# Another order of the engines' pieces in the last mixture of experts of a vision tower

### What is the reference?

```python
def _L1_ffn_ref(x, gate_w, gate_b, W1, b1, W2, b2):
    ...
    logits = xf @ gate_w + gate_b
    probs = jax.nn.softmax(logits, axis=-1)
    top2_vals, top2_idx = jax.lax.top_k(probs, 2)
    cw = jnp.zeros((N, Ee), dtype=xf.dtype).at[jnp.arange(N)[:, None], top2_idx].add(top2_vals)

    def step(acc, params):
        w1, bb1, w2, bb2, we = params
        h = jax.nn.gelu(xf @ w1 + bb1, approximate=False)
        y = h @ w2 + bb2
        return (acc + we[:, None] * y, None)
...
    h = h + _L1_attn_ref(_layernorm(h, axis=-1), ...)
    h = h + _L1_ffn_ref(_layernorm(h, axis=-1), ...)
```

### What does the change do?

The bias product now writes bank 1, which the gates' turn uses too, in place of one of the two banks of the downs; downs take the banks by the expert's number alone. A down now always waits for the weighting two experts before it, across blocks too. The gates' turn waits for the bias addition of the block before. On TensorE the turn of the tokens stands behind the ups of experts 2 and 3, and the gates' turn behind the downs of 2 and 3. ScalarE's copies and its exponential, and VectorE's choice and bias addition, get other places in their lists; the bias addition moves to the next step (lag 3). No piece of work is added or taken away.

```diff
-        p_h, p_y = bank[2:6], bank[6:8]
+        p_bias, p_h, p_y = bank[1], bank[2:6], bank[6:8]
...
             def down(i, par, e):
 
                 pe.wait_ge(h_ready, i * 2 * EXPERTS + (2 * e + 2))
-                if e == 1:
-                    wait_former(pe, partial, i, ago=1)
-                else:
-                    wait_count(pe, weighted_ready, i, EXPERTS, max(e - 1, 0))
+                wait_count(pe, weighted_ready, i, EXPERTS, e - 1)
...
-                        mm = pe.matmul(p_y[(par + e) % 2][lo:hi, b * C:(b + 1) * C],
+                        mm = pe.matmul(p_y[e % 2][lo:hi, b * C:(b + 1) * C],
...
             def turn_gates(i, par):
                 pe.wait_ge(gates_ready, i + 1)
-                wait_former(pe, gates_copied, i, ago=1)
+                wait_former(pe, partial, i, ago=1)
...
             def bias(i, par):
 
                 pe.wait_ge(gates_copied, i + 1)
-                pe.wait_ge(weighted_ready, i * EXPERTS + (EXPERTS - 1))
-                pe.matmul(p_y[par][0:TB, :], gatesT[par][:], b2[:], start=True, stop=True).then_inc(bias_mm, 1)
+                pe.matmul(p_bias[0:TB, :], gatesT[par][:], b2[:], start=True, stop=True).then_inc(bias_mm, 1)
...
-            pipeline(pe, [(1, turn), (2, turn_gates), (2, two(up, 2)), (1, gate), (2, two(down, 0)), (2, two(up, 4)),
-                          (2, two(down, 2)), (2, two(up, 6)), (2, two(down, 4)), (1, two(up, 0)), (2, two(down, 6)),
+            pipeline(pe, [(2, two(up, 2)), (1, turn), (2, two(down, 0)), (2, two(up, 4)), (1, gate), (2, two(down, 2)),
+                          (2, turn_gates), (2, two(up, 6)), (2, two(down, 4)), (1, two(up, 0)), (2, two(down, 6)),
                           (2, bias)], NBLK)
...
-            pipeline(act, [(1, copy_turned), (2, copy_gates), (2, gelu_some(2, 6)), (1, exp), (2, gelu_some(6, EXPERTS)),
-                           (1, gelu_some(0, 2))], NBLK)
+            pipeline(act, [(2, gelu_some(2, 4)), (1, copy_turned), (2, gelu_some(4, 6)), (2, copy_gates),
+                           (2, gelu_some(6, EXPERTS)), (1, gelu_some(0, 2)), (1, exp)], NBLK)
...
-            pipeline(dve, [(2, weigh_some(0, 2)), (3, finish), (1, choose), (2, weigh_some(2, 4)), (0, add_rnn),
-                           (0, norm.bind_centre(dve)), (2, weigh_some(4, 6)), (0, norm.bind_sum(dve)),
-                           (1, choose_second), (2, weigh_some(6, EXPERTS)), (1, make_gates), (2, add_bias)], NBLK)
+            pipeline(dve, [(2, weigh_some(0, 2)), (3, add_bias), (3, finish), (2, weigh_some(2, 4)), (0, add_rnn),
+                           (0, norm.bind_centre(dve)), (2, weigh_some(4, 6)), (0, norm.bind_sum(dve)), (1, choose),
+                           (2, weigh_some(6, EXPERTS)), (1, choose_second), (1, make_gates)], NBLK)
```

More of the change, by code:

```diff
@@ L1387, in weigh @@
                     wait_count(dve, acc_ready, i, EXPERTS - 1, max(e - 4, 1) if e >= 4 else e - 3)
-                    dve.tensor_tensor(by_batch(weighted[e % 4][:]), by_batch(p_y[(par + e) % 2][0:TB, :]),
+                    dve.tensor_tensor(by_batch(weighted[e % 4][:]), by_batch(p_y[e % 2][0:TB, :]),
                                       gates[par][:, e::EXPERTS].unsqueeze(2).broadcast_to([TB, B, C]), ALU.mult)\
@@ L1394, in add_bias @@
                 wait_count(dve, stored[par], i, 8, -8 * par)
-                dve.tensor_tensor(result[par][:], block_cols(hidden, i), p_y[par][0:TB, :], ALU.add)\
+                dve.tensor_tensor(result[par][:], block_cols(hidden, i), p_bias[0:TB, :], ALU.add)\
                    .then_inc(partial, 1)
```

### What did one profiled run look like?

One profiled execution on the slowest core, in us unless ns is written; L12 is line 12 of the kernel. 1 busy time (PEld: TensorE's weight loads), 2 busy tenths in 40 slices (PEclk: granted clock), 3 DMA queues, 4 the chain that ended last, 5 costly groups with the idle time before them and its releaser, 6 DMA issues. The chain is left out here.

```text
span 4900.8 us, 593477 instructions
## 1 busy us (share of the span) xinstructions
PE 4510.4 (92%) x275028; PEld 3737.5 (76%) x275028; DVE 1901.7 (39%) x4639; ACT 1926.8 (39%) x7566; POOL 798.4 (16%) x624
## 2 busy tenths in 40 slices
PE   7988998999998899999999999999999999788888
PEld 6765665444444899999999999999999999655555
DVE  5755565888887111111111111111111111477776
ACT  3431111223232344444444444444444444455554
POOL 1113443222232000000000000000000000255555
PEclk9989999999999899999999999999999999888888
DMA  1110000000000000000000000000000000000000
GB/s 39 44 28 5 0 0 10 8 8 9 7 9 10 15 5 5 5 5 5 5 5 5 5 5 5 5 5 5 5 5 5 5 5 5 24 19 19 21 20 16
DMA packets 112033, 50.39 MB, mean 10 GB/s; under 512 B 100013, under 2 KB 100846, under 8 KB 111966
## 3 DMA queue, kind: packets, MB, share of 16 engines
q1 hardware_dynamic: 110222, 48.17, 4.4%
q10 hardware_dynamic: 1744, 1.28, 0.1%
HBM read 30.10 MB, written 19.27 MB: 10 GB/s over the span
## 5 line engine op out<-in xcount | busy, mean ns | idle before, releaser
L1022 PE MATMUL bank<-rn_h,rn_w_hh 128*32 128x8 f32 x200960 | 2409.1, 179 | 84.8 <-ACT rn_h L1147 78.0
L1022 PEld LDWEIGHTS bank<-rn_h,rn_w_hh 128*32 128x32 f32 x200960 | 2129.2, 111 | 120.0 <-ACT rn_h L1147 112.8
L1147 ACT ACTIVATE rn_h<-bank 128x16 f32<-128x16 f32 x6280 | 1157.6, 184 | 1464.2 <-PE bank L1022 1226.4
L1022 PE MATMUL bank<-rn_h,rn_w_up 128*32 128x32 f32 x25120 | 598.8, 201 | 0.0
L1135 DVE COPY rn_late<-rn_h 128x64 f32<-128x64 f32 x784 | 146.1, 186 | 1094.4 <-ACT rn_h L1147 1094.4
L1118 DVE TENSOR_TENSOR rn_fc<-bank,rn_fc_bias 64x64 f32<-64x64 f32 x393 | 85.2, 217 | 1205.5 <-PE bank L1050 1205.5
L1022 PEld LDWEIGHTS bank<-rn_h,rn_w_up 128*32 128x32 f32 x25120 | 433.7, 110 | 4.8
L164 POOL MEMSET n_minus_half<- 112x8 f32 x4 | 0.4, 105 | 2674.2 <-POOLq L946 2630.6
L783 PE MATMUL bank<-ec_w_down,ec_hT 128*112 128x512 f32 x896 | 403.4, 598 | 30.1 <-DVE ec_weighted L904 30.1
L783 PEld LDWEIGHTS bank<-ec_w_down,ec_hT 128*112 128x112 f32 x896 | 153.9, 177 | 251.8 <-issue 194.0
L1305 ACT ACTIVATE ep_m_hT<-bank,ep_m_b 128x448 f32<-128x448 f32 x448 | 250.2, 634 | 121.1 <-PE bank L1243 120.8
(11 more groups left out here) (184 smaller groups left out, 4577.9 us busy)
## 6 DMA issues: line engine op xcount, KB each, us to landing
rn_rnn_x<-normed_turned SPq DMA_DIRECT2D x787, 8.0 KB, 1.9
wa_x<-in_x SPq DMA_DIRECT2D x28, 448.0 KB, 4.5
normed_turned<-ec_xT_rnn SPq DMA_DIRECT2D x28, 224.0 KB, 2.7
rnn_out<-rn_fc SPq DMA_DIRECT2D x392, 16.0 KB
ep_rnn<-rnn_out SPq DMA_DIRECT2D x28, 224.0 KB, 2.7
out<-ep_result SPq DMA_DIRECT2D x28, 224.0 KB, 2.3
ec_w_down<-in_ffn_w_down SPq DMA_DIRECT2D x1, 512.0 KB, 3.8
rn_w_hh<-in_rnn_w_hh SPq DMA_DIRECT2D x2, 256.0 KB, 2.9
```

The costliest lines, as they stand in the source:

```text
L1022: return pe.matmul(dst.rearrange("p t b -> p (t b)"), weights, moving, start=start, stop=False, skip_group_check=True, tile_position=(0, Q ...
L1147: act.activation(h[layer][:, :, s % STEP_LOOP], sums[layer][s // GROUP % 2][:, :, s % GROUP], ACT.Tanh)\
```

### How long did it take before?

| what | before |
|---|---|
| median of three runs | 4908.9 us (4906.9 to 4910.9) |
| the profiled execution's own time | 4902.62 us |
| its span in the profile | 4900.8 us |
| TensorE busy over the span | 4510.4 us (92%) |
| VectorE busy over the span | 1901.7 us (39%) |
| ScalarE busy over the span | 1926.8 us (39%) |
| mean granted TensorE clock | 0.968 |

### Did it help?

Faster: a run takes 2.7% less time than it did.

The kernel takes 4776.51 us after the change (median of four runs, 4773.14 to 4782.27) against 4909.64 us for the kernel before on the same chip, a ratio of 0.9731 with a 95% interval of 0.9714 to 0.9748. That is 133 us less; 103 us less had been predicted.

The account below looks back on a forecast made before the run. VectorE's sequence was taken as the bound: 19.05 us plus 1.1 us of meshing waits, about 20.15 us a block, 3.8 us less, 103 us over 27 periods. Forecast 4806 us, 8 times in 10 between 4785 and 4840.

Parts of the forecast that it names:

- nearly all of the 4.93 us wait ahead of the first weighting goes: Block boundary of the last stage: VectorE's first weighting, waiting 4.93 us for TensorE, was to lose nearly all of that.
- some meshing waits remain, 1.1 us a block, since TensorE makes ups 4 and 5, the gate product and down 2 (3.4 us) while VectorE has only 1.4 us of work ahead of weighting 2: Ahead of weighting 2 in each block: VectorE was still to wait for TensorE, estimated at 1.1 us a block.
- VectorE's own sequence of 19.05 us is then the bound: Each block of the last stage: VectorE's sequence with its dependent steps, 23.98 − 4.93 = 19.05 us, was to be the bound.
- TensorE, kept busy, sheds its slow boundary work, from 20.07 to about 18.5 us: TensorE at the block boundary: eight up matmuls at 1.77 instead of 3.36 us, its busy time 20.07 to about 18.5 us.
- ScalarE's exponential, put last with its two table loads, holds back the gelus: ScalarE: gelus of experts 2 and 3 late, ups 4 and 5 wait, blocks grow 1 us, about 4936 us; slower given 0.05.

### Why was the prediction wrong in its size?

The direction and the main cause held; the time, 4776.5 us, is below the lower end of the range (4785 us), because the prediction charged 1.1 us a block for a wait that isn't there.

The main cause of the 133 us is that TensorE, whose pieces run in a fixed order, no longer stands at the new gates before it may do the next block's first ups and downs. With the gates' turn alone moved from the head of TensorE's list to mid-block, the kernel of before took 4799.5 us, 111 us less than before. With it put back at the head and nearly all else as after the change, it took 4994.9 us, 84 us more than before.

- Step "nearly all of the 4.93 us wait ahead of the first weighting goes": right. The first weighting starts 0.23 us after the gates, and the block fell from 23.9 to 19.0 us; 4.9 us over 27 periods are 132 us.
- Step "some meshing waits remain, 1.1 us a block, since TensorE makes ups 4 and 5, the gate product and down 2 (3.4 us) while VectorE has only 1.4 us of work ahead of weighting 2": this is the step that failed. The term should have been nothing. (Its own two figures would have given 2.0 us; the 1.1 us was an estimate that does not follow from them.) It let ups 4 and 5 begin with the first weighting. They wait for no weighting at all: they began 2.1 us before it, and only downs 2 and 3 were left. VectorE's weightings waited for downs in the first block and the last two alone, 8.8 us in all, and in the 25 blocks between not once. The term of 1.1 us over 27 periods is 30 us, as much as the whole miss (4806 − 4776.5). The wait exists where TensorE is behind: with the gates' turn put back at the head of TensorE's list, weighting 2 waited 1.96 us.
- Step "VectorE's own sequence of 19.05 us is then the bound": right in the sum, and shown by making it shorter. With half of GpSimd's sum left out, VectorE's busy time fell from 17.6 to 14.2 us a block, a block fell to 17.09 us and the chain of waits went over to TensorE. But the sequence did not stay the same: the two last operations of the gates fell from 1.0 and 1.3 us to 0.23 us each, while the second key rose from 0.23 to 1.32 us and the final sum from 0.68 to 1.27 us. That the sum came out at 19.0 us again was partly chance; with VectorE's old list and the rest of the change the kernel took 4766.3 us, about 10 us less.
- Step "TensorE, kept busy, sheds its slow boundary work, from 20.07 to about 18.5 us": right in kind, too small in size. It is busy for 17.3 us at a granted clock of 1.00, the upper of its two levels (2.4 GHz), where the mean had been 0.86. The prediction counted the gain of ups 2 and 3 alone (1.6 us); the token turn (0.95 to 0.60 us), the gates' turn (0.63 to 0.36 us) and the bias product (1.38 to 1.11 us) became shorter too. How much this gives by itself was measured by adding products that nobody reads to the idle places of the kernel before: 4863.1 us, 48 us less than before, 36% of the change's gain. The Trainium skill, "TensorE: Matmul & The Clock Gate", Part 1, says that the clock is set by how busy the array has been lately. The trace agrees: before, TensorE stood idle for 2.5 us ahead of the bias product and 1.3 us ahead of the gates' turn, and the ups behind them took 3.36 us at a granted clock of 0.50, the lower level (1.2 GHz); with products filling part of that idle time the same ups took 1.77 us.
- Rival "ScalarE's exponential, put last with its two table loads, holds back the gelus": it did not come about. In the trace after, the gelus of experts 2 and 3 start right behind the second table load, at 4448.58, and are done 1.4 us before ups 4 and 5 begin (4452.21), which is when downs 0 and 1 end.

Of the change's parts, added in this order, the gates' turn in mid-block gives 111 us and the bias product's bank 3 us, no more than the runs scatter. The token turn, the gate product and ScalarE's list, moved together and not told apart, give 30 us; VectorE's new list takes about 10 us back.

### What carries over to other kernels?

In a software pipeline on engines with a fixed order, look for the piece that turns one engine's latest result around and stands ahead of work that doesn't need it; here moving that piece behind this work was worth 111 of 4911 us, the chain up to the next engine's first wait and, with TensorE kept busy, the time that its lower clock had cost. When working out what wait remains, start each piece from what it really waits for, and not from the place where the other engine stands. In this kernel the same operation of VectorE with both inputs in SBUF took 0.23 us in one order and 1.20 us in the other, depending on what GpSimd was doing beside it; so which of them are long has to be read again after each move.

### What did the runs show of the hardware?

An operation of VectorE on 112x64 with two inputs in SBUF took 1.32 us beside GpSimd's additions and 0.23 us without them. It lasted until GpSimd's running operation ended. The timeline of the kernel after:

```profile
4449.57 2.62 POOL L1415 TENSOR_TENSOR ep_acc<-ep_acc,ep_m_weighted 112x512 f32<-112x512 f32 x2
...
4449.99 0.94 DVE L1364 TENSOR_TENSOR ep_m_second<-ep_m_second,ep_m_top 112x64 f32<-112x64 f32 x1
...
4450.96 1.32 DVE L685 SCALAR_TENSOR_TENSOR ep_m_key<-ep_m_second,ep_m_order 112x64 f32<-112x64 f32 x1
4452.31 0.22 DVE L686 TENSOR_REDUCE ep_m_last<-ep_m_key 112x8 f32<-112x64 f32 x1
4452.56 0.22 DVE L687 TENSOR_TENSOR ep_m_hot<-ep_m_key,ep_m_last 112x64 f32<-112x64 f32 x1
```

GpSimd's two additions end at about 4450.88 and 4452.19 (taking half of the 2.62 us for each); VectorE's two operations end at 4450.93 and 4452.28. As soon as GpSimd is done, the like of them takes 0.22 us. With half as many columns in GpSimd's additions these two operations took 0.50 and 0.23 us on average (0.95 and 1.20 us with all columns), and the kernel took 50 us less, though VectorE did the same work. The Trainium skill, "SBUF — State Buffer", "Who interferes with whom", says that an operation of VectorE with two inputs in SBUF contends with one of GpSimd that reads SBUF, and that the ports they share are an exclusive lock; the trace agrees, with 1.32 us beside 0.23 us. The weightings, with one input in PSUM, kept to 0.68 us.

Idle time cost TensorE twice, as a wait and by the lower clock behind it: filling part of the idle time of the kernel before with products that nobody reads raised the granted clock from 0.86 to 1.00 and made the kernel 48 us faster. Where TensorE stood still for 7.00 us, with the gates' turn back at the head of its list, the ups behind took 3.36 us again.
